# Query spill of a cross-attention kernel: DRAM layout by head group and token tile

### What does this kernel compute?

```python
h = layernorm(x)
q = rmsnorm(h @ Wq + bq) * qn_w          # [16, 16 heads, 112, 128]
k = rmsnorm(ctx @ Wk + bk) * kn_w        # 4 heads, each serves a group of 4 query heads
v = ctx @ Wv + bv
x = x + softmax(q @ k.T / sqrt(128) + mask) @ v @ Wo
h = layernorm(x)
x = x + expert_ffn(h, argmax(h @ router)) + shared_ffn(h)   # 8 experts, silu-gated
```

### What was edited?

The two DRAM tensors of the spilled queries were `[128, 16 heads, 1792 tokens]`; they become `[128, 4 groups, 14 tiles, 4 heads, 128 tokens]`. A store writes 2 KB in one run for each partition, where it was 4 runs of 512 bytes. A load of 112 tokens goes tile by tile: one DMA for each part where the batch lies in one tile (batches 0, 7, 8 and 15), two DMAs for each part otherwise, and the wait of TensorE counts them.

```diff
-        q_dram = [nc.dram_tensor(f"q_{n}", [128, NH, TOK], F32, kind="Internal").ap() for n in ("hi", "lo")]
+        q_dram = [nc.dram_tensor(f"q_{n}", [128, NKV, NT, G, 128], F32, kind="Internal").ap() for n in ("hi", "lo")]
...
+        def q_runs(b):
+            first, past = b * S, (b + 1) * S
+            return [(i, max(first, i * 128) - first, max(first, i * 128) - i * 128, min(past, i * 128 + 128) - max(first, i * 128))
+                    for i in range(first // 128, (past + 127) // 128)]
...
             def store_q(u):
                 i, g = tile_of(u), group_of(u)
                 sp.wait_ge(qT_lo, u + 1)
                 for n in range(2):
-                    sp.dma_start(q_dram[n][:, g * G:(g + 1) * G, i * 128:(i + 1) * 128],
+                    sp.dma_start(q_dram[n][:, g, i],
                                  qo_part[u % 2][n][:].bitcast(F32).rearrange("p (h n) -> p h n", h=G)).then_inc(q_stored[u % 2], 16)
...
             def load_q(s):
                 b, g = s // NKV, s % NKV
                 for n in range(2):
-                    sp.dma_start(qT_part[s % Q_RING][n][:].bitcast(F32).rearrange("p (h n) -> p h n", h=G),
-                                 q_dram[n][:, g * G:(g + 1) * G, b * S:(b + 1) * S]).then_inc(q_back[s % Q_RING], 16)
+                    for i, at, first, count in q_runs(b):
+                        sp.dma_start(qT_part[s % Q_RING][n][:].bitcast(F32).rearrange("p (h n) -> p h n", h=G)[:, :, at:at + count],
+                                     q_dram[n][:, g, i, :, first:first + count]).then_inc(q_back[s % Q_RING], 16)
...
             def score(b, g, s, heads):
                 for h in heads:
                     if h == 0:
-                        pe.wait_ge(q_back[s % Q_RING], 32 * (s // Q_RING + 1))
+                        pe.wait_ge(q_back[s % Q_RING], sum(32 * len(q_runs(r // NKV)) for r in range(s % Q_RING, s + 1, Q_RING)))
```

### What did one profiled run look like?

The page is one execution under the profiler, slowest core; times in us unless marked ns, Lnnn a source line. Parts: engine busy times, 40 slices in busy tenths (PEclk is TensorE's granted clock), DMA queues, the critical chain, the costliest instruction groups (busy, mean ns, idle before and its releaser), DMA issues.

```text
span 1366.2 us, 22072 instructions
## 1 busy us (share of the span) xinstructions
PE 1326.9 (97%) x6791; PEld 1119.6 (82%) x6791; DVE 1001.1 (73%) x2565; ACT 817.1 (60%) x2281; POOL 284.8 (21%) x380
## 2 busy tenths in 40 slices
PE   7899998999999999999999999999999999999997
PEld 5688876888888888888888888888887887777775
DVE  7697756888888878887888877544436344999996
ACT  5575555667777767666666665322212123998995
POOL 3343442111111111111111120000001010233433
PEclk9999999999999999999999999999999999999998
DMA  6756744448433333232333334464325543886331
GB/s 216 236 168 202 204 124 139 138 152 230 102 98 84 104 92 96 84 104 67 99 90 98 104 90 122 150 200 131 117 84 209 184 173 116 238 231 166 80 77 37
DMA packets 245919, 185.65 MB, mean 136 GB/s; under 512 B 111032, under 2 KB 207916, under 8 KB 245803
## 3 DMA queue, kind: packets, MB, share of 16 engines
q1 hardware_dynamic: 230728, 152.79, 37.9%
q10 hardware_dynamic: 9378, 18.49, 4.2%
q0 software_dynamic: 5696, 12.97, 3.9%
HBM read 119.70 MB, written 66.35 MB: 136 GB/s over the span
## 4 chain that ended last, share of the span: by engine, by line
PE 76%; issue 10%; POOL 5%; DVE 5%; ACT 2%; DMA 0%; POOLq 0%; ACTq 0%; DVEq 0%; SPq 0%
PE score_ps L304 11%; PE score_ps L306 11%; PE score_ps L305 10%; PE o_ps L304 5%; PE o_ps L306 5%; PE o_ps L305 5%; PE k_ps L304 4%; PE k_ps L306 4%; PE k_ps L305 4%; PE pT_ps L1688 4%; POOL small L1162 4%; PE v_ps L304 2%; PE v_ps L305 2%; PE v_ps L306 2%; PE turn_ps L1688 2%
## 5 line engine op out<-in xcount | busy, mean ns | idle before, releaser
L1314 ACT ACTIVATE probs<-probs,small 112x375 f32<-112x375 f32 x256 | 155.6, 609 | 81.2 <-DVE small L1484 77.8
L1479 DVE CUSTOM_DVE_ANT_0 probs<-score_ps,mask_sb 112x375 f32<-112x375 f32 x256 | 139.8, 546 | 48.0 <-PE score_ps L306 44.9
L436 DVE TENSOR_TENSOR chunk_lo<-expert_sb,chunk_hi 128x512 fp32r<-128x512 f32 x248 | 157.6, 686 | 10.4 <-ACT chunk_hi L431 8.7
L431 ACT CAST chunk_hi<-expert_sb 128x512 fp32r x248 | 144.2, 620 | 20.9 <-PE o_ps L306 11.2
L1168 POOL TENSOR_SCALAR small<-small 125x4 f32<-125x4 f32 x48 | 9.3, 193 | 469.7 <-ACT k_squares L1250 469.4
L1250 ACT ACTIVATE k_squares<-k_sb 125x128 bf16<-125x128 f32 x192 | 57.1, 298 | 75.2 <-DVE k_sb L1421 75.2
L1492 DVE TENSOR_SCALAR probs<-probs,small 112x375 f32<-112x375 f32 x256 | 94.7, 413 | 4.6
L304 PE MATMUL score_ps<-kT_hi,qT_hi 128*112 128x376 f32 x256 | 85.8, 335 | 1.9 <-DVE qo_lo L1414 1.8
L305 PE MATMUL score_ps<-kT_lo,qT_hi 128*112 128x376 f32 x256 | 85.4, 333 | 0.0
L306 PE MATMUL score_ps<-kT_hi,qT_lo 128*112 128x376 f32 x256 | 85.3, 333 | 0.0
L1345 ACT CAST pT_hi<-pT_ps 125x448 fp32r<-125x448 f32 x128 | 61.9, 532 | 33.3 <-PE pT_ps L1688 33.3
(11 more groups left out here) (253 smaller groups left out, 3869.1 us busy)
## 6 DMA issues: line engine op xcount, KB each, us to landing
q_hi<-qo_hi SPq DMA_DIRECT2D x56, 256.0 KB, 2.3
q_lo<-qo_lo SPq DMA_DIRECT2D x56, 256.0 KB, 2.8
qT_hi<-q_hi SPq DMA_DIRECT2D x64, 224.0 KB, 3.2
qT_lo<-q_lo SPq DMA_DIRECT2D x64, 224.0 KB, 3.5
attended<-o_sb SPq DMA_DIRECT2D x64, 224.0 KB, 2.4
at_raw<-attended SPq DMA_DIRECT2D x14, 1024.0 KB, 5.5
ctx_raw<-ctxT SPq DMA_DIRECT2D x14, 750.0 KB, 4.8
xs_rows<-zeros SPq DMA_DIRECT2D x4, 1344.0 KB
```

The source lines that it names most:

```text
L431: nc.scalar.copy(chunk_part[k % RING][0][:], chunk_of(held, k)).then_inc(chunk_hi, 1)
L436: nc.vector.tensor_tensor(chunk_part[k % RING][1][:], chunk_of(held, k), chunk_part[k % RING][0][:].bitcast(F32), ALU.subtract).then_inc(c ...
L1314: nc.scalar.activation(probs[s % 2][0:S, h, :], probs[s % 2][0:S, h, :], ACT.Exp, bias=neg_top[:, h:h + 1], accum_out=total[:, h:h + 1]).t ...
L1479: nc.vector.tensor_tensor_reduce(probs[s % 2][0:S, h, :], score_ps[h % 2][0:S, 0:SE], mask_sb[:], 1.0, LOWEST, ALU.add, ALU.max, top[:, h: ...
```

### How fast was the old version?

| | before |
|---|---|
| time, median of 3 | 1369.13 us (1367.81 to 1371.21) |
| profiled execution, its own time | 1367.94 us |
| its span | 1366.2 us |
| TensorE busy | 1326.9 us, 97% |
| VectorE busy | 1001.1 us, 73% |
| ScalarE busy | 817.1 us, 60% |
| mean granted TensorE clock | 0.993 |
| packets of queue q1, its share of the 16 engines' span | 230728, 37.9% |
| packets under 512 B, all queues | 111032 |

### What was expected?

The prediction took TensorE to bound the kernel, in the load stretch and the store stage alike. 2.8 us at the stage's end plus about 1 us of other waits made 3.8 us: 1369.1 - 3.8 = 1365.3 us, range 1360.5 to 1369.8.

### Did it help?

The edit hardly moved the run time (-0.26%).

The changed kernel takes 1365.74 us (median of 19 runs, 1363.42 to 1369.58) against 1369.38 us for the kernel before beside it (19 runs, 1367.3 to 1374.28). The ratio is 0.9974, 95% interval 0.9966 to 0.9983: 3.6 us faster, between 2.3 and 4.7 us.

The account below looks back on a forecast made before the run.

Parts of the forecast that it names:

- what the input loads gain when the stores leave the queue sooner: First 235 us: stores leave the DMA queue sooner for the input loads, valued at nothing.
- Loads worth nothing: From 300 to 860 us: split query loads, issued about two slots ahead, stay early even at double landing time; zero.
- The strongest way to the other side: Split loads crowd the queue, one transfer late per batch, 0.3 us for 16 batches: near 1374 us; slower by over 0.3%: 0.07.
- The stores reach the end only through TensorE's own waits: First 235 us: late stores reach TensorE in its waits, 5.5 us for scaled queries and 1.8 us for last qo_lo.
- the 2.8 us at the end of the stage back: End of the first 235 us: a q_lo store lies 2.79 us on the chain; earlier release returns 2.8 us.
- about 1 us of the other waits: First 235 us: earlier release of the stores returns about 1 us of TensorE's other waits.

### Why was the prediction right in its total and wrong in where it comes from?

The main cause: a store of queries lets go of its staging buffer sooner when it is written as one 2 KB run in each partition and not as four of 512 bytes. The place where such a wait stops TensorE longest is near 50 us, where the stores share the DMA engines with 1 MB of weights and 750 KB of context: there one store took 7.5 us to land where it took 8.6. With the long stores alone, each load in one issue and so with queries of other tokens in the batches that straddle two tiles, the kernel took 1364.35 us against 1368.23 us, ratio 0.9974, the same as the whole change (1365.74 against 1369.38 us, ratio 0.9974). That the release of the buffer is the way is shown from the other side: with four staging buffers the kernel took 1357.71 us with the short runs and 1357.67 us with the long ones (5 runs each, which spread over nearly 2 us). That also bears out that the prediction valued at nothing what the input loads gain when the stores leave the queue sooner.

Loads worth nothing: right. The prediction held that the split query loads, 224 issues in place of 128, come two slots ahead and reach nothing. With the split loads alone the kernel took 1367.91 us against 1368.23 us, interval of the ratio 0.9988 to 1.0006. They do cost the DMA engines something, a busy share of 0.43 for 0.38 from 300 to 860 us at the same 104 GB/s, in a stretch where TensorE waits for no load.

The strongest way to the other side, a late transfer in each batch for 0.3 us sixteen times: didn't happen. TensorE is busy 556.7 of those 560 us, as before.

The stores reach the end only through TensorE's own waits: right in kind. ScalarE's 26.9 us behind the stores became 19.3 us in the trace after, and the kernel gained 3.6 us. How little ScalarE's sum says is seen with the split loads alone: the stores were as before and the sum was 21.8 us, and the kernel gained nothing. Most of ScalarE's waits are hidden behind TensorE's work.

The step that failed is the larger of the two terms of the forecast gain, "the 2.8 us at the end of the stage back". The chain of waits did have a piece of 2.79 us there for a store, but it is 2.36 us after the change, and TensorE's wait for the last low part, 1.8 us, is 1.7 us after. With four buffers for the units before the last eight it is 2.1 us. That place gave 0.1 to 0.4 us, not 2.8. A store lands only 0.3 to 0.5 us sooner where the DMA engines are not crowded, and a piece on a chain is what could be won if the whole wait vanished, not what a shorter wait gives.

The other term, "about 1 us of the other waits", agrees with the traces: TensorE's longest stop, near 56 us, went from 3.8 to 2.8 us, and its waits for scaled queries from 5.5 to 4.5 us in sum. Such a figure varies by about 1 us between executions: the traces of the split loads alone and of the long stores alone have 5.0 and 2.4 us for the stop, 6.7 and 5.1 us for the sum. Two thirds of the gain by that count were still missing, and a part of them hangs on a term the prediction didn't have, TensorE's clock. After the stop near 56 us the granted clock is 0.50 from 60 to 65 us, the 1.2 GHz level, and 15 matrix instructions run where 25 to 28 do at full clock. The Trainium skill, "TensorE: Matmul & The Clock Gate", section "What's actually happening", says that the clock is gated by how busy TensorE has been, and its section "HAM oscillation — how this bites in real kernels" that a wait for DMA makes what comes behind it start slow. The trace agrees with that rule, with the 0.50 right behind the stop.

With the long stores more runs keep their clock, but the length of the stop alone doesn't decide it: behind stops of 5.0, 3.8, 2.8 and 2.4 us in the four traces with two buffers the clock from 60 to 65 us was 0.66, 0.50, 0.50 and 0.67. Of 19 runs of the changed kernel 6 have a mean clock of 0.996 or more, of 12 with the long stores alone 7, of 23 of the kernel before none and of 11 with the split loads alone none. Compared at equal mean clock the changed kernel is 1.1 to 1.8 us faster, and 0.7 to 1.4 us more go with the clock; for the long stores alone an estimate gives 2.0 and 1.5 us. This split is worked out from the runs' mean clocks, which are rounded to 0.001, and no run held the clock fixed; that the clock carries a third or more of the gain is likely, not shown. That a stop taken away keeps the clock is shown: with a third staging buffer, in both kernels, it is 1.00 in every window of 5 us up to 300 us, and with that buffer alone the kernel before took 1359.97 us. At the end of the stage the clock is less settled: it fell there in the profiled executions with two and with four buffers and not in those with three, and no run tells why.

So the total, 3.8 us forecast and 3.6 us measured, agrees partly by luck: 2.8 us were counted where 0.1 to 0.4 us came, and 0.7 to 1.5 us of clock were not counted. With about 1 us for the other waits that makes 1.8 to 2.9 us of the 3.6 us, and where the rest lies stays open: both traces with two buffers and long stores are of long executions (1369.21 and 1368.87 us) and don't show the gain.

Why longer runs shorten a store is seen in the DMA share: from 100 to 140 us the same 204 GB/s take 0.57 of the engines' time where they took 0.69. The Trainium skill, "DMA: Bandwidth & Descriptors", section "Why small descriptors are slow (HBM only)", names a fixed cost for each packet and for each operation in transfers that touch HBM; the trace agrees in kind, with a 256 KB store landing in 2.0 and 2.3 us where it took 2.3 and 2.8 us.

### What carries over to other kernels?

When an engine waits for a store to free a staging buffer, look for the one place where that wait stops TensorE, and count the clock behind the stop as well as the stop itself. Making each store land 13% and 18% sooner gave 3.6 us, a third buffer alone gave 8.3 us, and with four buffers the length of the runs made no difference that could be seen. Here, where the wait was for a release, depth was the stronger cure, and space that a later phase owns lent it. A median time to landing hides the wait that counts: the q_lo store's was 2.8 us over the stage and 8.6 us in the burst near 50 us. And one trace is one execution: where a gain is 0.3% of the time, trace another execution of the same kernel before a change in a wait is put down to the edit.

### What did the runs show of the hardware that was not expected?

Splitting a load into unequal pieces, down to 32 KB in runs of 64 bytes, cost nothing in its landing: 3.0 to 3.2 us for 32 KB beside 3.4 us for the unsplit 224 KB. The sizes between them landed in 2.8 to 3.6 us at the median, so the landing time hardly depends on the size here.

The mean clock differs between executions of one and the same program: runs of the changed kernel spread over 6.2 us (1363.42 to 1369.58), with mean clocks of 0.992 to 0.996. In its profiled execution TensorE's clock fell near 175 us behind a stop of 2.1 us, and in that of the kernel before it stayed up at the same place behind one of 1.7 us. With a third staging buffer the times lie closer: the five runs of the changed kernel spread over 2.2 us then.
